# Router in one sweep and experts written out, with a shared index tile, in a gated cross-attention block

## The chip, the cores and the metric

One core of a Trainium2 chip runs the kernel. The metric is device time in microseconds; the profile is of one execution.

## The reference, cut to what matters

The block works on x of 8 streams x 512 tokens x 256 numbers (4096 tokens). Four residual steps follow each other: an mLSTM cross-attention, a mixture of eight experts, a retrieval step over the context, and two layers of local attention. The change is in the second:

```python
xn = layernorm(x)                                   # 4096 tokens of 256
probs = softmax(xn @ gate_w.T)                      # 8 experts
order = argsort(-probs); csum = cumsum(sorted probs)
k_idx = first position where csum >= 0.9            # the token's experts: those up to it
R = p_sorted - rank  (rank 1..8), -1e9 where not chosen
keep = the 512 tokens of highest R for each expert  # capacity 4096 / 8
scores = where(chosen & keep, probs, 0)
h = gelu(xn @ w1[e].T)                              # 256 -> 256
y = sum over e of scores[:, e] * (h @ w2[e].T)
x = x + tanh(g_ffn[0]) * y
```

## The kernel before, in words

`program` runs phases in order: normalize, scan, mlstm, **router**, routing, **expert**, retrieval, layer. Each phase is a block in which every engine has its own instruction stream, with semaphores between them, and it ends when all engines are through. `Ring` hands out the eight PSUM banks in a fixed order of groups; `take` makes TensorE wait until the bank's last content has been moved, `ready` and `moved` are the waits for a filled and for an emptied bank. `hold` is a wait on GpSimd or VectorE that also counts itself.

**Router (`router_phase`, L738).** A loop of two turns, four streams of 512 tokens in each. SP loads the gate weights (L778), then x of each stream (L782; in the second turn once the stream's old rows have been normalized). VectorE takes the statistics of four streams (L724, L727), GpSimd makes the factors (L733, L735), VectorE normalizes four streams into `row` (L817). TensorE transposes each stream (eight transposes, L881), ScalarE copies each bank of four out (L861), TensorE then multiplies with the gate weights, eight columns wide (L888, stream after stream, after all transposes of the turn), and VectorE copies the logits (L823). Over the 128 values a partition holds per turn (16 tokens x 8 experts) follow the softmax (L826 to L832, the exponential on ScalarE, L863), the pairwise order of the experts of each token over 16 x 8 x 8 = 1024 elements (L836 to L839: greater, equal, equal times a triangle, the sum), the reductions that give rank and preceding probability (L840 to L842), and the small steps that end in the priorities `K.R` (L851). As soon as the probabilities are there, ScalarE's queue stores the rows with them to memory (L866).

**Routing.** A search for each expert's threshold, then lists of tokens, which end as indices in `K.idx`; TensorE computes the retrieval's scores beside it.

**Experts (`expert_phase`, L1106).** A loop of two turns of four experts. For each, GpSimd copies the expert's indices to a tile of its own (L1168) and gathers 512 rows with four indirect transfers (L1171). TensorE transposes them (L1244), multiplies with w1 (L1253) and, after ScalarE's Gelu (L1206), with w2 (L1262). In the ring's order a step holds the transposes of expert k, the hidden layer of k-1, the output of k-2. VectorE scales y with the gate's share (L1228). GpSimd then copies the indices again (L1156) and adds the rows to x in memory with four indirect transfers that accumulate (L1160). In the second turn GpSimd alternates: adds of the expert of the turn before, gathers of this turn's, and a wait for the landing of those adds; at the end adds follow adds, each set after the landing of the last. SP loads w1 and w2 (L1148, L1149): of four experts at once, of the others when the buffer has been used.

## Time and profile before

| | before |
|---|---|
| median of 3 runs | 2052.1 us (2048.98 to 2053.27) |
| the profiled execution: time, span | 2057.56 us, 2055.8 us |
| TensorE busy in the span | 1649.6 us (80%) |
| VectorE | 1290.6 us (63%) |
| ScalarE | 893.4 us (43%) |
| GpSimd | 809.6 us (39%) |
| HBM | 53 GB/s over the span |

The shares are means over all phases. Most of the span, from about 600 us on, is the layer phase, in which TensorE is the busy engine. The phases of the change lie between 226 us and 543 us; what limits them is read from windows and the timeline of these stretches, not from the shares.

### The profile page before, as it was taken

The page shows a single profiled execution, that of the slowest core. Times are in us where ns is not written, and L with a number is a line of the kernel's source. Part 1 is how long each engine was busy: PE and PEld are TensorE (multiplying, and loading weights), DVE is VectorE, ACT ScalarE, POOL GpSimd, SP SyncE. Part 2 cuts the span into 40 slices and gives each one's busy share as a digit, 9 for nine tenths or more (in the row PEclk, how much of TensorE's full clock was granted, in tenths as well). Part 3 has the DMA queues.
Part 4 walks back from the last instruction along what each step waited for, and adds up shares of the span by engine and source line. Part 5 has one row for each costly group of instructions (what it writes and reads, how often), then busy time and mean ns, then how long its engine had stood idle before and what let it go on. Part 6 is the DMA issues. An engine that isn't in the chain of part 4 may idle for free.

```text
span 2055.8 us, 34331 instructions
## 1 busy us (share of the span) xinstructions
PE 1649.6 (80%) x10467; PEld 1322.5 (64%) x10467; DVE 1290.6 (63%) x3558; ACT 893.4 (43%) x2340; POOL 809.6 (39%) x715
## 2 busy tenths in 40 slices
PE   7598237766268889889898988889798898989888
PEld 3488235544246668668666866766686686668667
DVE  7378467611267765865775685577658657756855
ACT  2444003021155733743482473257337434824732
POOL 5167310067347521630551263055216305512630
PEclk9765557888689999999999999989999999999999
DMA  5434420064462001000000100400010000001001
GB/s 164 115 121 129 134 84 1 1 155 70 115 204 67 22 21 43 22 11 32 23 22 22 43 22 11 139 12 22 21 43 22 11 32 23 22 21 43 22 11 52
DMA packets 108292, 110.59 MB, mean 54 GB/s; under 512 B 16668, under 2 KB 103440, under 8 KB 108080
## 3 DMA queue, kind: packets, MB, share of 16 engines
q1 hardware_dynamic: 74992, 74.17, 11.9%
q10 hardware_dynamic: 26944, 25.32, 3.7%
q0 software_dynamic: 6144, 8.52, 2.5%
q8 instruction: 102, 1.67, 0.3%
q14 instruction: 110, 0.90, 0.1%
HBM read 68.92 MB, written 39.08 MB: 53 GB/s over the span
## 4 chain that ended last, share of the span: by engine, by line
PE 48%; DVE 11%; issue 6%; ACT 4%; SPq 0%; DMA 0%; ACTq 0%; DVEq 0%; POOL 0%; POOLq 0%
PE layer_bank L124 10%; PE layer_bank L125 10%; PE layer_bank L126 10%; PE layer_bank L2152 4%; PE layer_bank L2139 4%; PE layer_bank L2125 4%; ACT layer_scores L1973 3%; PE layer_bank L2048 2%; DVE layer_o L1795 1%; DVE layer_o L1796 1%; PE layer_bank L2032 1%; PE layer_bank L2066 1%; DVE layer_ss L1757 1%; DVE layer_scores L1725 1%; PE layer_bank L2076 1%
## 5 line engine op out<-in xcount | busy, mean ns | idle before, releaser
L1658 POOL TENSOR_TENSOR layer_along_t<-layer_along_t,layer_scores 128x1024 f32<-128x1024 f32 x64 | 174.0, 2720 | 344.0 <-DVE layer_scores L1726 339.0
L1973 ACT ACTIVATE layer_scores<-layer_scores,layer_nmax 128x256 f32<-128x256 f32 (+1 forms) x512 | 240.2, 475 | 63.0 <-DVE layer_nmax L1822 63.0
L1822 DVE CUSTOM_DVE_ANT_0 layer_scores<-layer_bank,layer_mask 128x256 f32<-128x256 f32 (+1 forms) x512 | 169.1, 386 | 50.4 <-PE layer_bank L2125 45.2
L124 PE MATMUL layer_bank<-layer_wqkv_high,layer_hT 128*128 128x512 f32 x384 | 159.0, 414 | 33.9 <-DVE layer_wqkv_low_r L1711 23.9
L2139 PE MATMUL layer_bank<-keep_ident,layer_scores 128*128 128x128 f32 x896 | 134.9, 292 | 50.8 <-DVE layer_o L1796 24.0
L2004 ACT ACTIVATE layer_scores<-layer_bank,layer_b_g 128x512 f32<-128x512 f32 x96 | 66.0, 688 | 245.9 <-PE layer_bank L126 245.9
L2139 PEld LDWEIGHTS layer_bank<-keep_ident,layer_scores 128*128 128x128 f32 x896 | 100.9, 146 | 94.6 <-issue 35.1
L1677 POOL TENSOR_TENSOR layer_scores<-layer_scores,layer_rden 128x256 f32<-128x256 f32 (+1 forms) x128 | 103.2, 828 | 133.3 <-DVE layer_rden L1769 133.3
L125 PE MATMUL layer_bank<-layer_wqkv_low_r,layer_hT 128*128 128x512 f32 x384 | 153.9, 401 | 0.0
L126 PE MATMUL layer_bank<-layer_wqkv_high,layer_oT 128*128 128x512 f32 x384 | 153.6, 400 | 0.0
L124 PE MATMUL layer_bank<-layer_hT,layer_w_high 128*128 128x512 f32 (+1 forms) x352 | 140.2, 398 | 14.7 <-DVE layer_oT L1810 14.7
L2125 PE MATMUL layer_bank<-layer_qkT 64*128 64x256 f32 (+1 forms) x1024 | 139.9, 394 | 11.4 <-DVE layer_scores L1726 6.1
L125 PE MATMUL layer_bank<-layer_oT,layer_w_high 128*128 128x512 f32 (+1 forms) x352 | 140.1, 398 | 0.0
L126 PE MATMUL layer_bank<-layer_hT,layer_w_low_r 128*128 128x512 f32 (+1 forms) x352 | 139.2, 396 | 0.0
L1680 POOL TENSOR_TENSOR layer_scores<-layer_scores,layer_rden 128x1024 f32<-128x1024 f32 x64 | 121.3, 1895 | 37.9 <-DVE layer_rden L1769 37.9
L1955 ACT ACTIVATE layer_scores<-layer_bank 128x512 f32<-128x512 f32 x128 | 75.7, 600 | 131.7 <-PE layer_bank L126 131.3
L2152 PE MATMUL layer_bank<-layer_probsT,layer_v 128*64 128x128 f32 (+1 forms) x1280 | 132.2, 341 | 0.0
L1724 DVE TENSOR_TENSOR layer_along_t<-layer_bank,layer_along 128x512 f32<-128x512 f32 x128 | 84.7, 662 | 59.9 <-ACT layer_scores L1955 38.4
L124 PE MATMUL layer_bank<-layer_w_high,layer_qkT_r 128*128 128x256 f32 x320 | 95.6, 299 | 18.3 <-DVE layer_qkT_r L1853 18.3
L2152 PEld LDWEIGHTS layer_bank<-layer_probsT,layer_v 128*64 128x64 f32 x1280 | 80.9, 144 | 43.2 <-issue 19.3
L2125 PEld LDWEIGHTS layer_bank<-layer_qkT 64*128 64x128 f32 x1024 | 82.1, 196 | 40.8 <-issue 17.3
L124 PEld LDWEIGHTS layer_bank<-layer_wqkv_high,layer_hT 128*128 128x128 f32 x384 | 74.0, 193 | 51.0 <-issue 28.8
(333 smaller groups left out, 4408.9 us busy)
## 6 DMA issues: line engine op xcount, KB each, us to landing
layer_y<-y SPq DMA_DIRECT2D x18, 512.0 KB, 3.8
mlstm_m<-running_max SPq DMA_DIRECT2D x16, 512.0 KB, 6.7
layer_along_t<-x SPq DMA_DIRECT2D x16, 512.0 KB, 4.5
y<-layer_o ACTq DMA_DIRECT2D x16, 512.0 KB, 3.9
out<-layer_along_t ACTq DMA_DIRECT2D x16, 512.0 KB, 4.5
expert_rows<-router_row ACTq DMA_DIRECT2D x8, 528.0 KB, 4.6
first_ctx<-ctx SPq DMA_DIRECT2D x8, 512.0 KB, 8.8
nrm_x<-x SPq DMA_DIRECT2D x8, 512.0 KB, 9.0
```

Of the source, the lines that this page charges most:

```text
L124: nc.tensor.matmul(out, wh, dh, start=start, stop=False)
L125: nc.tensor.matmul(out, wh, dl, start=False, stop=False)
L126: return nc.tensor.matmul(out, wl, dh, start=False, stop=stop)
L1658: nc.gpsimd.tensor_tensor(T1[i][:], T1[i][:], T2[i], ALU.add).then_inc(*roped.up())
L1677: ins = nc.gpsimd.tensor_tensor(x, x, share.broadcast_to([P, 2, (i + 1) * P]), ALU.mult)
L1680: ins = nc.gpsimd.tensor_tensor(x, x, rden[u % RB][:].unsqueeze(2).broadcast_to([P, NT, 2 * P]), ALU.mult)
L1724: nc.vector.tensor_tensor(T1[b][:, heads, :], x, wide(At[:, i, c, :].unsqueeze(1), [P, LH, LD]), ALU.mult)
L1822: ins = nc.vector.tensor_tensor_reduce(SM[k % RB][:, c, own, :], psum[:, own, :], mask[:, own, :], -1.0, 3.0e38, ALU.add, ALU.min, nmax[k ...
L1973: ins = nc.scalar.activation(x, x, ACT.Exp, bias=nmax[k % RB][:, c:c + 1], scale=-1.0, accum_out=den[k % RB][:, c:c + 1])
L2125: mm = nc.tensor.matmul(banks[b][:, (i * 2 + a) * P:(i * 2 + 2) * P], QKT[s][part, pair, w * P:(w + 1) * P], QKT[s][part, PAIRS_H + pair, ...
L2139: mm = nc.tensor.transpose(bank[:, (2 * i + a) * P:(2 * i + a + 1) * P], SM[u % RB][:, 2 * b + i, a, :], K.ident[:])
L2152: mm = nc.tensor.matmul(bank[b * LD:(b + 1) * LD, first * P:last * P], V[s][:, j, 2 * pair + b, :], part, start=(n == 0), stop=(n == len(b ...
```

## The change

The router's loop is gone. All eight streams have buffers of their own; SP loads x of stream 0 first, then the gate weights, then the rest. VectorE measures one stream ahead of the one it normalizes. TensorE transposes stream b and then makes the logits of stream b-1. The steps from the maximum on are done once, over 256 and 2048 elements. The order of the experts is found by fourteen narrow comparisons into a cleared tile `ahead`: greater-or-equal against the experts with a lower index, greater against those with a higher one. SP, not ScalarE, stores the rows.

The experts' loop is gone too. Weights of all eight experts have buffers and are loaded at once. GpSimd takes the indices from `K.idx` directly, without copies; it gathers for four experts, and then goes add e, gather e+4. Before the adds of expert e it waits for the landing of those of e-1. TensorE's and ScalarE's steps now hold the output of k-2 first, then the hidden layer of k-1, then the transposes of k.

The semaphores for the arrival of x are shared by router and retrieval (16, then 32 counts), and an unused semaphore of the layer phase is dropped.

```diff
             def _(sp):
-                sp.dma_start(gw[:], A["gate_wT"]...).then_inc(w_in, 16)
-                with sp.Fori(0, TURNS) as t:
-                    for s in streams:
-                        sp.wait_ge(*normed.prev(t, NT * (s + 1)))
-                        sp.dma_start(X[s][:], xb[t * FOUR + s]).then_inc(x_in[s].sem, 16)
+                for b in range(B):
+                    sp.dma_start(X[b][:], xb[b]).then_inc(x_in[b], 16)
+                    if b == 0:
+                        sp.dma_start(gw[:], A["gate_wT"]...).then_inc(w_in, 16)
...
+                sp.wait_ge(rows_ready, 1)
+                for b in range(B):
+                    sp.dma_start(gb[b], XG[b]).then_inc(stored, 16)
                 sp.wait_ge(dummies, 32)
+                sp.wait_ge(stored, 16 * B)
...
             def _(pool):
                 nc.gpsimd.memset(zero[:], 0.0).then_inc(zeroed, 1)
+                nc.gpsimd.memset(ahead[:], 0.0).then_inc(cleared, 1)
...
             def _(v):
+                measure(0)
+                for b in range(B):
+                    if b + 1 < B:
+                        measure(b + 1)
+                    normalize(b)
+                for b in range(B):
+                    logits(b)
...
-                    nc.vector.tensor_tensor(gt[:], other, own, ALU.is_gt).then_inc(*step.up())
-                    then(nc.vector.tensor_tensor(eq[:], other, own, ALU.is_equal))
-                    then(nc.vector.tensor_tensor(eq[:], eq[:], tri[:]..., ALU.mult))
-                    then(nc.vector.tensor_tensor(gt[:], gt[:], eq[:], ALU.add))
+                for e in range(E_):
+                    own = lambda n: prob[:, :, e:e + 1].broadcast_to([P, T8, n])
+                    if e:
+                        nc.vector.tensor_tensor(ahead[:, :, e, 0:e], prob[:, :, 0:e], own(e), ALU.is_ge).then_inc(ordered, 1)
+                    if e + 1 < E_:
+                        nc.vector.tensor_tensor(ahead[:, :, e, e + 1:E_], prob[:, :, e + 1:E_], own(E_ - 1 - e), ALU.is_gt).then_inc(ordered, 1)
...
             def _(pe):
+                for b in range(B + 1):
+                    if b < B:
+                        pe.wait_ge(normed, NT * (b + 1))
...
+                            mm = nc.tensor.transpose(bank[:, i * P:(i + 1) * P], XG[b][:, i, k * P:(k + 1) * P], K.ident[:])
+                    if b:
+                        c = b - 1
+                        pe.wait_ge(*ring.moved(0, ("xT", c, KD - 1)))
...
+                            mm = nc.tensor.matmul(bank[:, i * E_:(i + 1) * E_], XT[c % RING][:, k, i * P:(i + 1) * P], gw[:, k, :],
...
@@ expert_phase @@
-                        sp.wait_ge(*ring.used(t, ("y", s, SLOTS // 2 - 1)))
+                for e in range(E_):
+                    sp.dma_start(W1[e][:], w1[e]).then_inc(w_in[e], 16)
+                    sp.dma_start(W2[e][:], w2[e]).then_inc(w_in[e], 16)
...
+                def gather(e):
+                    if e >= FOUR:
+                        hold(pool, K.pool_passed, *ring.ready(0, ("xT", e - FOUR, KD - 1)))
+                        hold(pool, K.pool_passed, share, e - FOUR + 1)
+                    for i in range(SLOTS):
+                        pool.indirect_dma_start(GX[e % FOUR][:, i, :], None, K.xg_d[:, :],
+                                                bass.IndirectOffsetOnAxis(ap=K.idx[:, e, i:i + 1], axis=0)).then_inc(rows_in[e], 16)
+                def add_rows(e):
+                    if e:
+                        hold(pool, K.pool_passed, added[e - 1], 16 * SLOTS)
+                    for i in range(SLOTS):
+                        if i % 2 == 0:
+                            hold(pool, K.pool_passed, *ring.moved(0, ("y", e, i // 2)))
+                        pool.indirect_dma_start(K.x2_d[:, :], bass.IndirectOffsetOnAxis(ap=K.idx[:, e, i:i + 1], axis=0),
+                                                Y[e % FOUR][:, i, :], None, compute_op=ALU.add).then_inc(added[e], 16)
+                for e in range(FOUR):
+                    gather(e)
+                for e in range(E_):
+                    add_rows(e)
+                    if has(e + FOUR):
+                        gather(e + FOUR)
+                pool.wait_ge(added[E_ - 1], 16 * SLOTS)
...
-            groups += [(("xT", k, i), "S") for i in range(KD) if has(k)]
-            groups += [(("hT", k - 1, i), "S") for i in range(KF) if has(k - 1)]
-            groups += [(("y", k - 2, i), "V") for i in range(SLOTS // 2) if has(k - 2)]
+            groups += [(("y", k - 2, i), "V") for i in range(SLOTS // 2) if has(k - 2)]
+            groups += [(("hT", k - 1, i), "S") for i in range(KF) if has(k - 1)]
+            groups += [(("xT", k, i), "S") for i in range(KD) if has(k)]
```

## Rows read from the trace of the kernel before

**Rows 1.** Windows: us; busy (x) of PE, PEld, DVE, ACT, POOL; clock, DMA, GB/s.

```profile
306.00:410.80 104.80, 77.88 (x486) 56.14 (x486) 73.77 (x176) 23.50 (x32) 9.14 (x27) 0.79 0.03 1
410.80:543.30 132.50, 71.36 (x256) 48.53 (x256) 15.96 (x40) 24.01 (x37) 84.72 (x80) 0.77 0.50 96
```

**Rows 2.** Timeline, router's first turn: start, us, engine, line, operation, [idle before].

```profile
226.30 0.38 SPq L778 DMA_DIRECT2D router_gate_w<-gate_wT  x1
...
227.06 17.00 SPq L782 DMA_DIRECT2D router_x<-x  x8
...
230.97 1.41 DVE L724 BATCH_NORM_STATS2 router_halves<-router_x 128x6 f32<-128x256 f32 x4 [13.91 <-DMA router_x<-x]
...
238.26 5.24 DVE L817 TENSOR_SCALAR router_row<-router_x,router_stats,router_rstd 128x256 f32<-128x256 f32 x16
```

**Rows 3.** Timeline, router: copies of transposes (ScalarE) and of logits (VectorE).

```profile
250.89 0.19 DVE L823 COPY router_logits<-router_bank 128x32 f32<-128x32 f32 x1 [1.59 <-PE router_bank L888]
...
277.67 0.60 ACT L861 ACTIVATE router_xT<-router_bank 128x512 f32<-128x512 f32 x1 [0.26 <-PE router_bank L881]
...
293.13 0.19 DVE L823 COPY router_logits<-router_bank 128x32 f32<-128x32 f32 x1 [3.22 <-PE router_bank L888]
```

**Rows 4.** Windows inside the router, and one of the stage ahead of it.

```profile
246.00:249.00 3.00, 3.00 (x29) 3.00 (x28) 0.19 (x1) 0.39 (x1) 0.00 (x0) 1.00 0.98 317
...
286.00:293.00 7.00, 7.00 (x34) 6.99 (x33) 0.38 (x2) 0.00 (x0) 0.00 (x0) 0.50 0.00 0
...
142.00:172.00 30.00, 27.69 (x197) 25.55 (x199) 26.75 (x46) 14.15 (x48) 24.62 (x13) 0.50 0.61 177
```

**Rows 5.** Timeline, VectorE: comparisons, the router's last row, one of 256 elements.

```profile
295.27 1.23 DVE L836 TENSOR_TENSOR router_greater<-router_row 128x1024 f32<-128x1024 f32 x1
...
296.42 1.22 DVE L837 TENSOR_TENSOR router_equal<-router_row 128x1024 f32<-128x1024 f32 x1
...
305.35 0.38 DVE L851 TENSOR_TENSOR second_priorities<-router_priority,router_selected 128x128 f32 x1
...
356.23 0.42 DVE L1004 TENSOR_TENSOR route_gtm<-second_priorities,route_T 128x256 f32<-128x256 f32 x1
```

**Rows 6.** Stores of the second turn: timeline; GB/s from 295, slices of 0.2 us.

```profile
295.41 3.41 ACTq L866 DMA_DIRECT2D expert_rows<-router_row  x4
...
GB/s 0 0 0 0 0 0 79 343 370 354 343 264 385 385 338 349 354 338 306 370 364 364 344 343 327 348 354 364 359 354 338 370 364 343 354 343 370 227 5 0
```

**Rows 7.** Timeline, the experts' start: GpSimd and TensorE.

```profile
416.18 0.94 POOL L1171 DMA_INDIRECT expert_rows<-expert_rows,expert_gather_idx  x1 [0.30 <-issue]
...
422.65 1.97 PE L1244 MATMUL expert_bank<-keep_ident,expert_rows 128*128 128x128 f32 x8 [16.91 <-DMA expert_rows<-expert_rows,expert_gather_idx]
...
426.62 4.51 PE L1253 MATMUL expert_bank<-expert_xT,expert_w 128*128 128x512 f32 x8
...
435.28 3.62 PE L1262 MATMUL expert_bank<-expert_w,expert_hT 128*128 128x256 f32 x16
...
438.96 1.65 POOL L1160 DMA_INDIRECT x<-expert_y,expert_add_idx  x1 [4.40 <-DVE expert_y L1228]
```

**Rows 8.** Timeline of GpSimd alone: adds, gathers and copies of indices.

```profile
444.64 1.55 POOL L1160 DMA_INDIRECT x<-expert_y,expert_add_idx  x1 [0.30 <-issue]
...
447.27 1.04 POOL L1171 DMA_INDIRECT expert_rows<-expert_rows,expert_gather_idx  x1 [0.87 <-POOL expert_gather_idx L1168]
...
451.16 0.96 POOL L1171 DMA_INDIRECT expert_rows<-expert_rows,expert_gather_idx  x1 [0.30 <-issue]
...
453.26 1.63 POOL L1160 DMA_INDIRECT x<-expert_y,expert_add_idx  x1 [0.94 <-DVE expert_y L1228]
```

**Rows 9.** Timeline, GpSimd's last adds.

```profile
516.51 0.19 POOL L1156 COPY expert_add_idx<-second_slot_tokens 128x4 int32<-128x4 int32 x1 [2.47 <-DMA x<-expert_y,expert_add_idx]
...
517.60 1.57 POOL L1160 DMA_INDIRECT x<-expert_y,expert_add_idx  x1 [0.90 <-POOL expert_add_idx L1156]
...
533.89 1.55 POOL L1160 DMA_INDIRECT x<-expert_y,expert_add_idx  x1 [0.30 <-issue]
```

More of the change, by code:

```diff
@@ L753, in router_phase @@
-        vare, rstd = ([R.sb(f"{n}{s}", [NT]) for s in streams] for n in ("vare", "rstd"))
-        lg, zz, ex, rank, prec, sel, q = (R.sb(n, [T4, E_]) for n in "logits shifted exps rank before selected priority".split())
-        mx, sm, rc = (R.sb(n, [T4]) for n in "max sum inverse".split())
-        gt, eq, bp = (R.sb(n, [T4, E_, E_]) for n in "greater equal before_by".split())
+        X = [R.sb(f"x{b}", [NT, D]) for b in range(B)]
+        rows = R.sb("row", [T8, ROW])
+        XG = [rows[:, b * NT:(b + 1) * NT, :] for b in range(B)]
@@ new lines, in router_phase @@
+        XT = [R.sb(f"xT{i}", [KD, S]) for i in range(RING)]
+        halves = [R.sb(f"halves{b}", [NT, 6]) for b in range(B)]
+        stats = [R.sb(f"stats{b}", [NT, 2]) for b in range(B)]
+        vare, rstd = ([R.sb(f"{n}{b}", [NT]) for b in range(B)] for n in ("vare", "rstd"))
+        lg, zz, ex, rank, prec, sel, q = (R.sb(n, [T8, E_]) for n in "logits shifted exps rank before selected priority".split())
+        mx, sm, rc = (R.sb(n, [T8]) for n in "max sum inverse".split())
+        ahead, bp = (R.sb(n, [T8, E_, E_]) for n in "ahead before_by".split())
@@ new lines, in _, with then, measure, normalize @@
+                credit(v, ring.emptied["V"])
+                def then(ins):
+                    ins.then_inc(*step.up())
+                    v.wait_ge(*step.now(0))
+                def measure(b):
+                    v.wait_ge(x_in[b], K.arrivals[0])
+                    layernorm_stats(nc, v, 0, K, X[b], halves[b], stats[b], step, stat)
+                def normalize(b):
+                    v.wait_ge(rs, b + 1)
+                    for i in range(NT):
+                        nc.vector.tensor_scalar(XG[b][:, i, 0:D], X[b][:, i, :], stats[b][:, i, 0:1], rstd[b][:, i:i + 1],
+                                                ALU.subtract, ALU.mult).then_inc(normed, 1)
@@ new lines, in _ @@
+                v.wait_ge(*ring.moved(0, ("logits", B - 1)))
+                over = lambda x: x[:].unsqueeze(2).broadcast_to([P, T8, E_])
+                pairs = lambda x: x.broadcast_to([P, T8, E_, E_])
+                then(nc.vector.tensor_reduce(mx[:], lg[:], AX, ALU.max))
+                nc.vector.tensor_tensor(zz[:], lg[:], over(mx), ALU.subtract).then_inc(shifted, 1)
+                v.wait_ge(expd, 1)
+                then(nc.vector.tensor_reduce(sm[:], ex[:], AX, ALU.add))
+                then(nc.vector.reciprocal(rc[:], sm[:]))
@@ L868, in _ @@
-                for s in streams:
-                    act.wait_ge(*stored[s].at(TURNS, 0))
+                credit(act, ring.emptied["S"])
+                for b in range(B):
+                    if b >= RING:
+                        act.wait_ge(*ring.ready(0, ("logits", b - RING)))
+                    for k in range(KD):
+                        act.wait_ge(*ring.ready(0, ("xT", b, k)))
+                        nc.scalar.activation(XT[b % RING][:, k, :], ring.bank(("xT", b, k))[:], ACT.Copy).then_inc(*ring.out(("xT", b, k)))
@@ L1281, in retrieval_phase @@
         g_in, tgs = R.sem("g_in"), R.sem("tanh_ready")
-        x_in = [R.sem(f"x_in{b}") for b in range(B)]
+        x_in = K.arrived
         y_out, x_out = [R.sem(f"y_out{i}") for i in range(RING)], R.sem("x_out")
@@ L2211, in program @@
                 with second.stack:
+                    K.arrived, K.arrivals = [second.sem(f"arrived{b}") for b in range(B)], [16, 32]
                     K.R = second.sb("priorities", [E_, B, NT])
```

329 lines of the change are left out of this document (116 added, 213 removed).

## The prediction

> **What bounds the kernel now.** I read the windows by stage first, since the change touches only two stages of a span of 2055.8 us and the page's averages hide them. The router lasts from 226.3 to 305.7 [rows 2, 5] and the experts' stage from 410.8 to 543.3, where GpSimd is busy 84.7 us of 132.5 and no other engine more [rows 1]. Each is a chain of waits, so I read both in order of time.
>
> Router, per turn of four streams: VectorE measures, then normalizes four streams (238.26 - 230.97 = 7.29 us, then 5.24), TensorE transposes and multiplies, VectorE waits for it and runs a long tail alone, and nothing of the next turn begins before the tail is over [rows 2, 3, 5]. Two turns put two tails in line. Experts: the reader is to see that GpSimd issues one indirect transfer after another, nearly without pause, from 412 to 535 [rows 7 to 9]. Its queue is the bound there.
>
> **Router, front.** The x load goes ahead of the gate weights: 227.06 - 226.30 = 0.76 us, so the first measurement starts at 230.2 instead of 230.97 [rows 2]. A stream then costs VectorE 7.29/4 = 1.82 to measure and 5.24/4 = 1.31 to normalize, in the order m0 m1 n0 m2 n1: n0 ends at 235.2, n1 at 238.3. VectorE would be through with all eight at 230.2 + 8 x 3.13 = 255.3. GpSimd's clearing of `ahead` stands before its first factor; taken at VectorE's price for 2048 elements (2.3, below) it has cover while the first x is loading, some 4 us.
>
> TensorE now runs T0, T1, L0, T2, L1 ... T7, L6, L7 (T: eight transposes, L: the multiplications for the logits). What it costs hangs on its clock. At half clock (0.50 granted, 1.2 GHz) T is twice the 0.86 us from one copy by ScalarE to the next, 1.71; L is 3.41 (idle 3.22 and the copy's 0.19). At full clock (2.4 GHz) L is 1.78 [rows 3]. In the kernel before, the clock is 1.00 while L follows a solid run of transposes, and then falls to 0.50 within the L's although TensorE is busy for all 7.00 us of the window; and from 142 to 172 it stays at 0.50 with TensorE busy 27.7 of 30 us [rows 4]. So a busy TensorE isn't enough; solid transposes brought the clock, the L's lost it. The new order breaks up the solid runs. I take half clock throughout: T + L = 5.12 us, more than VectorE's 3.13, so TensorE sets the pace: 238.3 + 7 x 5.12 + 3.41 = 277.6, and 277.8 with the last copy. The bound on the other side is full clock (a rival below). Waits on ScalarE's copies are covered, as L(b-1) comes a whole T after its own transposes.
>
> **Router, tail.** All of it is now once, over 256 and 2048 elements instead of twice over 128 and 1024. A tensor_tensor of 256 takes 0.42, of 1024 1.23: 1.04 ns an element and 0.16 us fixed; without a wait between them the next starts 1.15 after (295.27 to 296.42), so 0.08 of the fixed part is hidden [rows 5]. Softmax: six steps of some 0.42 with the hop to ScalarE, 2.6 (maximum to probabilities); rows ready at 280.4. Fourteen comparisons have 8 x 7 x 32 = 1792 elements: 1.87 + 14 x 0.08 = 2.9 us (4.1 if nothing of the fixed part is hidden), in place of four passes of 1.23 in each turn, 9.8. Then reduce, product, reduce at 2.3 each, and six small ones, 2.4: 12.2 us after rows ready, 292.6.
>
> **What takes the tail's place.** The eight stores of the rows moved from ScalarE's queue to SP's, all behind rows ready, and the stage ends when they have landed. Four stores issued at 295.41 move 2.16 MB from 296.25 to 302.6, some 340 GB/s [rows 6]. Eight take twice 6.35 = 12.7, with 0.9 ahead and about 0.4 for the hop and the landing: 14.0, against VectorE's 12.2. So the stores come last, 280.4 + 14.0 = 294.4. SP's queue has only the two stores of zeros ahead of them, long issued. Before, the stage's last VectorE instruction ended at 305.73 [rows 5]. **Router: -11.3 us** (bounds: 277.6 can't be passed by more than a few idle hops, +3; full clock, -18).
>
> **Experts, start.** The index copies of GpSimd go. From the end of an add to the next gather there are now 447.27 - 446.19 = 1.08 us with a copy in it, against 0.30 between two gathers: 0.78 for each gather stream; from a gather's end (452.12) to the next add (453.26) 1.14 against 0.30: 0.84 for each add stream [rows 8]. Expert 0's fourth gather thus starts near 415.4 instead of 416.18, and GpSimd's sixteen gathers end at 415.4 + 12 x 1.25 + 0.95 = 431.4.
> SP now issues sixteen weight loads (4.2 MB) without waiting, where it issued eight. Under the first eight, expert 0's rows landed 6.4 us after their last issue (422.6 against 416.18) [rows 7]; I carry 6.4 over to expert 1: 415.4 + 5.0 + 6.4 = 426.8. It has no price as long as y of expert 0 needs only rows 0 and 1, which is what the new order does: T0 421.8 to 423.8, with ScalarE's copies 424.4, hidden layer 4.4 us (eight matmuls from 426.62 took 4.51) to 428.8, T1 to 430.8, then y and its scaling. Before, y's first half, its scaling and the hop took 438.96 - 435.28 = 3.7. So the first add is at 434.5 instead of 438.96 [rows 7]: **-4.5** (bounds: -7.3, when GpSimd is free; 0, if the rows land as late as the order before needed them).
>
> **Experts, the rest.** Now GpSimd goes add 0, gather 4, add 1, gather 5 ... Four times add and gather save 0.78 + 0.84 each: **-6.5**. The last three adds wait for the landing of the one before (idle 2.47, unchanged, as the wait stays) and then lose the copy and its 0.90: 1.09 becomes 0.3, three times: **-2.4** [rows 8, 9]. Add 7 ends at 522.0 instead of 535.44. What is late next is no engine: y of expert 7 needs gather 7, which ends near 485 (434.5 and four periods of 453.26 - 438.96 - 1.62 = 12.7), and TensorE needs some 15 us behind it, while GpSimd comes to add 7 at 515. The weight loads ahead of time are worth nothing else. **Experts: -13.4 us.**
>
> Routing, retrieval (it only counts its arrivals from 16 on) and the layers are unchanged. Sum: -11.3 - 13.4 = **-24.7 us**. The profiled execution took 2057.56 (span 2055.8), 5.5 over the median 2052.1; in such a run I expect 2032.9, and for the median 2052.1 - 24.7 = **2027.4**.
>
> **Rivals.**
> Full clock in the router's sweep. For it: TensorE never pauses after 238, and the clock is at 1.00 in part of the first turn. Against it: rows 4. VectorE would set the pace: 255.3 + T 0.9 + two L 3.6 = 259.8, with copy, softmax and stores 276.4, 18.0 less than 294.4: 2009.4. The Trainium skill (TensorE: Matmul & The Clock Gate, "What's actually happening") has it that the default is throttled and activity releases the throttle; read plainly it says 2009.4 here, but this trace shows 7 us of unbroken activity at 0.50. Chance 0.14; half of such runs may get only a part of it.
> The copies weren't what kept GpSimd. If the 1.1 us gaps come with changing from adds to gathers and stay, only the start's 4.5 is left of 13.4: 2036.3. For it: the idle behind a copy (0.90) is longer than the copy (0.19) [rows 9]. Against it: two gathers of one expert stand 0.30 apart. Chance 0.13.
> Slower. Routing, between the two, has TensorE busy 77.9 of 104.8 us at a mean clock of 0.79 [rows 1]. If the shifted start left it at half clock throughout, its work would be 77.9 x 0.79 / 0.50 = 123 us: 45 more, of which 27 has idle time as cover, so 18 to 45 on the path. It decides the sign from 24.7; at 32 the time is 2059. Against it: the stage begins at 0.50 before as well and gets its clock back by itself. Chance 0.03.
> The forecast has the remaining 0.70: the term that differs between it and the first rival is the one that I am least sure of.
>
> **How the numbers follow.** About 0.2% (4 us) can be told from no change. The forecast's own spread is 2019 to 2034 (first add, hops, some clock in routing). The range reaches up past the second rival's 2036.3 and down to part of the first: 2012 to 2037; outside are most of the full-clock case and the slower one, some 0.2. Faster 0.95, same 0.02, slower 0.03.
>
> **What would show it.** In the profile after: clock 0.50 in the sweep and logits copies bunched behind TensorE until about 277; one tail; the last store landing after VectorE's last instruction of the router; no copies on GpSimd, 0.3 us between its transfers also where adds and gathers meet, first add near 434.5 after the router's shift is taken out. I am wrong if the sweep ends near 260, if gaps of 1 us remain on GpSimd, or if the routing stage's length moves by more than some 4 us.

## The result, and the profile after

The kernel after takes 2032.76 us (median of 4 runs, 2025.34 to 2034.42) against 2052.68 for the kernel before on the same chip (4 runs): a ratio of 0.9893, 95% interval [0.9867, 0.9919], so 1.1% faster. The ratio is that of the means, which lie 22 us apart, with an interval of 17 to 27; the two medians lie 19.9 apart. All ratios of this document are taken from fast executions; two of the eight of e6_wide_compare took 2469 and 3954 us, for a reason that isn't known, and are left out of its ratio.

| | before | after |
|---|---|---|
| the profiled execution: time, span | 2057.56, 2055.8 us | 2034.42, 2032.7 us |
| TensorE busy | 1649.6 us (80%) | 1657.4 us (82%) |
| VectorE | 1290.6 us (63%) | 1285.0 us (63%) |
| ScalarE | 893.4 us (43%) | 888.8 us (44%) |
| GpSimd | 809.6 us (39%) | 808.0 us (40%) |

Cut at the first instruction of each stage (SP's load of x; GpSimd's first memset of the routing stage; SP's load of g; SP's first load of the retrieval stage), the profiles give the stage lengths below, in us. Each kernel was profiled twice.

| | router | routing | experts | all the rest |
|---|---|---|---|---|
| before | 79.71 | 104.80 | 132.48 | 1738.8 |
| before, second profile | 80.33 | 100.16 | 133.18 | 1744.0 |
| after | 70.60 | 99.65 | 120.71 | 1741.7 |
| after, second profile | 69.78 | 100.86 | 120.50 | 1735.1 |

The two changed stages lost 9.1 and 11.8 us in the first pair of profiles, 10.6 and 12.7 in the second: 20.9 and 23.2 together, on either side of the timed 22. The first profile of the kernel after has something that no other profile of this router shows: SP took 1.48 us for the load of the gate weights, where it took 0.50 in all others. The six other profiles whose router is exactly that of the kernel after (e11, e1, e4, e7, e8, e9) have 69.7 to 69.9 us for the stage, 0.8 less than 70.60, so its usual saving is nearer to 9.9. The windows of the three stages, which answer to [rows 1] (us; busy (x) of PE, PEld, DVE, ACT, POOL; clock, DMA, GB/s):

```profile
226.98:297.60 70.62, 40.88 (x192) 40.01 (x192) 39.34 (x132) 9.97 (x17) 12.86 (x19) 0.50 0.42 136
297.60:397.20 99.60, 73.44 (x486) 53.11 (x486) 73.66 (x176) 23.26 (x32) 8.96 (x27) 0.83 0.03 1
397.20:517.90 120.70, 69.46 (x256) 46.55 (x256) 15.74 (x40) 19.52 (x34) 81.25 (x64) 0.78 0.55 106
```

The reader is to see the 0.50 in the first line: TensorE had half clock (1.2 of 2.4 GHz) through the whole router. Windows inside the sweep show it beside a TensorE that is never idle in the first, second and fourth (they answer to [rows 4]):

```profile
241.00:246.00 5.00, 5.00 (x26) 5.00 (x25) 4.71 (x21) 1.19 (x2) 2.15 (x4) 0.50 0.80 262
246.00:256.00 10.00, 10.00 (x49) 9.70 (x47) 9.25 (x38) 2.39 (x4) 4.18 (x7) 0.50 0.00 0
256.00:273.00 17.00, 15.84 (x76) 15.73 (x76) 1.99 (x10) 3.91 (x7) 0.00 (x0) 0.50 0.00 1
273.00:280.00 7.00, 7.00 (x34) 6.96 (x33) 0.19 (x1) 0.86 (x2) 0.00 (x0) 0.50 0.00 0
```

The timeline of the router after, against [rows 2, 3, 5, 6] (start, us, engine, line, operation, [idle before]):

```profile
231.25 1.41 DVE L724 BATCH_NORM_STATS2 router_halves<-router_x 128x6 f32<-128x256 f32 x4 [13.49 <-DMA router_x<-x]
...
239.95 1.97 PE L884 MATMUL router_bank<-keep_ident,router_row 128*128 128x128 f32 x8 [1.12 <-DVE router_row L814]
...
257.04 0.38 DVE L820 COPY router_logits<-router_bank 128x32 f32<-128x32 f32 x3
257.27 1.12 PE L884 MATMUL router_bank<-keep_ident,router_row 128*128 128x128 f32 x4 [1.16 <-DVE router_logits L820]
...
273.22 6.83 PE L892 MATMUL router_bank<-router_gate_w,router_xT 128*128 128x8 f32 x32
...
280.09 0.19 DVE L820 COPY router_logits<-router_bank 128x32 f32<-128x32 f32 x1 [3.22 <-PE router_bank L892]
...
282.97 8.92 SPq L783 DMA_DIRECT2D expert_rows<-router_row  x8
...
294.72 0.59 DVE L858 TENSOR_TENSOR second_priorities<-router_priority,router_selected 128x256 f32<-128x256 f32 x1
297.65 0.07 DVE L969 MEMSET route_T<- 128x8 f32 x1 [2.34 <-PEq L771]
```

Read from the top: the second stream's transposes begin 13.0 us into the stage, TensorE then works with one hole (1.16 us at 257) until 280.05, rows are ready at 282.97, VectorE is through at 295.31, and the next stage begins only at 297.6, when the eight stores have landed.

The experts' stage after, against [rows 7 to 9]; TensorE's and GpSimd's lines of the timeline:

```profile
408.45 1.97 PE L1246 MATMUL expert_bank<-keep_ident,expert_rows 128*128 128x128 f32 x8 [16.30 <-DMA expert_rows<-expert_rows,second_slot_tokens]
411.15 5.75 PE L1239 MATMUL expert_bank<-expert_xT,expert_w 128*128 128x512 f32 x8 [0.73 <-issue]
416.73 1.04 PE L1246 MATMUL expert_bank<-keep_ident,expert_rows 128*128 128x128 f32 x8
417.60 3.70 PE L1229 MATMUL expert_bank<-expert_w,expert_hT 128*128 128x256 f32 x16
...
417.13 0.94 POOL L1154 DMA_INDIRECT expert_rows<-expert_rows,second_slot_tokens  x1 [0.30 <-issue]
421.40 1.64 POOL L1164 DMA_INDIRECT x<-expert_y,second_slot_tokens  x1 [3.33 <-DVE expert_y L1210]
...
434.04 1.63 POOL L1164 DMA_INDIRECT x<-expert_y,second_slot_tokens  x1 [0.30 <-issue]
...
482.35 1.55 POOL L1164 DMA_INDIRECT x<-expert_y,second_slot_tokens  x1 [3.12 <-DMA x<-expert_y,second_slot_tokens]
```

The stage starts at 397.23. Expert 0's rows are in 11.2 us later, GpSimd has issued its sixteen gathers at 418.07 and then waits 3.33 us for expert 0's output; from there its gaps are 0.30 (also where gathers and adds meet) until the last three experts, where it waits 3.1 us for the landing of the adds before.

### The profile page after: what moved, and what is told of

It is laid out like the page before. It is cut to its first block, busy times and chain, and to the rows that moved or that the text cites. A ratio compares the mean times of both kernels' runs of the same rounds, so it can differ in the third digit from the quotient of the medians.

```text
span 2032.7 us, 33930 instructions
## 1 busy us (share of the span) xinstructions
PE 1657.4 (82%) x10467; PEld 1331.6 (66%) x10467; DVE 1285.0 (63%) x3550; ACT 888.8 (44%) x2336; POOL 808.0 (40%) x698
## 4 chain that ended last, share of the span: by engine, by line
PE 50%; DVE 11%; issue 5%; ACT 4%; DMA 0%; ACTq 0%; DVEq 0%; POOL 0%; POOLq 0%; SPq 0%; PEldq 0%
PE layer_bank L124 11%; PE layer_bank L125 11%; PE layer_bank L126 11%; PE layer_bank L2134 4%; PE layer_bank L2121 4%; PE layer_bank L2107 4%; ACT layer_scores L1955 3%; PE layer_bank L2030 2%; DVE layer_o L1777 1%; DVE layer_o L1778 1%; PE layer_bank L2048 1%; PE layer_bank L2014 1%; DVE layer_ss L1739 1%; PE layer_bank L2058 1%; DVE layer_along_t L1706 1%
## 5 line engine op out<-in xcount | busy, mean ns | idle before, releaser
L2107 PE MATMUL layer_bank<-layer_qkT 64*128 64x256 f32 (+1 forms) x1024 | 140.8, 396 | 11.2 <-DVE layer_scores L1708 6.1
```

What stands on the lines that cost most here:

```text
L2107: mm = nc.tensor.matmul(banks[b][:, (i * 2 + a) * P:(i * 2 + 2) * P], QKT[s][part, pair, w * P:(w + 1) * P], QKT[s][part, PAIRS_H + pair, ...
```

## The experiments

Stage lengths come from each run's profile, as above. The time before the router and behind the experts moves from execution to execution in kernels that don't touch it (1733 to 1747 us together in all the profiles but the last), and so does routing (99.3 to 104.8), so the stages tell more than the total.

**One part alone (e1_old_experts, e2_old_router).** The kernel after with `expert_phase` of before, and the kernel after with `router_phase` of before (and its single arrival count).

> The new router with the experts' stage of the kernel before. Theory (the two parts add, each acts in its own stage): router 70.6 us as in the changed kernel, experts 132.5 as before, so about 9 us faster than before, ratio 0.9955, routing's own 5 us apart. Rival (routing became 5 us shorter because the new router hands over to it at another moment): then routing measures near 100 us here too, and the ratio is near 0.993.

> The old router with the new experts' stage. Theory: router 79.7, experts 120.7 us, so about 12 us faster than before, ratio 0.994. Rival (the shorter experts' stage is an effect of what comes ahead of it): it stays above 128 us here.

Measured: the new router alone 0.9948 [0.9929, 0.9967] (router 69.81, experts 131.57), the new experts alone 0.9941 [0.9919, 0.9963] (router 79.65, experts 120.82). The two ratios, -0.52% and -0.59%, add up to -1.11%, which is the -1.07% of the whole within the intervals. Each stage has its length of before, within 1 us, where its code is that of before: neither half is seen to give anything to the other. Routing took 101.8 and 101.4.

**The order of the work in the router (e3_blocks).** Four streams are transposed, then their four logits are made, and so again. VectorE's order goes with it: it measures four streams and then normalizes four, where the kernel after measures one stream ahead.

```diff
-                for b in range(B + 1):
-                    if b < B:
+                for h, c in [(h, c) for h in range(0, B, RING) for c in range(2 * RING)]:
+                    b = h + c
+                    if c < RING:
                         pe.wait_ge(normed, NT * (b + 1))
...
-                    if b:
-                        c = b - 1
+                    else:
+                        c = b - RING
...
-                measure(0)
-                for b in range(B):
-                    if b + 1 < B:
-                        measure(b + 1)
-                    normalize(b)
+                for h in range(0, B, RING):
+                    for b in range(h, h + RING):
+                        measure(b)
+                    for b in range(h, h + RING):
+                        normalize(b)
```

> The changed kernel with only the order of the router's sweep changed: two blocks of four streams, in each all transposes, then all logits; one tail as in the changed kernel. Theory (TensorE sets the sweep's pace, and short runs of transposes between the logits keep it at half clock; solid runs bring the full clock for a part): the clock reaches 1.00 in each block, the last logits come 7 to 9 us earlier than 53.1 us after the stage's start, and the router takes 62 to 64 us in place of 70.6. Rival (the chip's clock in the sweep has nothing to do with the order): clock 0.50 throughout, and the router at 70.6 or longer, since VectorE measures four streams before the first transpose can begin (+3 to 4).

The windows over the blocks in this kernel:

```profile
236.00:249.00 13.00, 13.00 (x93) 13.00 (x92) 12.42 (x51) 4.35 (x8) 5.15 (x8) 0.76 0.21 68
249.00:254.00 5.00, 5.00 (x34) 5.00 (x34) 2.67 (x12) 3.15 (x6) 0.00 (x0) 0.69 0.00 0
254.00:264.00 10.00, 9.36 (x67) 9.26 (x65) 1.14 (x5) 1.11 (x3) 0.00 (x0) 0.75 0.00 0
```

Shorter windows of the same stretch, two in each block's multiplications:

```profile
240.00:244.00 4.00, 4.00 (x39) 4.00 (x37) 3.56 (x18) 1.23 (x3) 2.48 (x4) 1.00 0.00 0
246.00:248.00 2.00, 2.00 (x11) 2.00 (x10) 2.00 (x9) 0.00 (x0) 1.35 (x2) 0.50 0.04 8
254.00:258.00 4.00, 4.00 (x39) 4.00 (x37) 0.38 (x2) 1.11 (x3) 0.00 (x0) 1.00 0.00 0
260.00:263.00 3.00, 3.00 (x15) 3.00 (x16) 0.18 (x1) 0.00 (x0) 0.00 (x0) 0.50 0.00 0
```

TensorE's timeline:

```profile
235.07 5.32 PE L885 MATMUL router_bank<-keep_ident,router_row 128*128 128x128 f32 x32 [39.19 <-DVE router_row L814]
240.22 9.07 PE L893 MATMUL router_bank<-router_gate_w,router_xT 128*128 128x8 f32 x64
249.14 5.12 PE L885 MATMUL router_bank<-keep_ident,router_row 128*128 128x128 f32 x32
254.09 9.27 PE L893 MATMUL router_bank<-router_gate_w,router_xT 128*128 128x8 f32 x64
```

All 192 instructions take 28.3 us (235.07 to 263.36), where the stream-wise order takes 40.1 (239.95 to 280.05) for 184 of them, without the first stream's transposes. The clock is granted in part (0.76, 0.69, 0.75) where it was 0.50 throughout: it rises during each run of 32 transposes (0.89 from 238 to 240, 0.98 from 252 to 254), stands at 1.00 behind them and is back at 0.50 before the 64 multiplications behind it are through, although TensorE is busy all the while. That is what the prediction read from [rows 4], and it is no accident of one execution: all nine profiles with the stream-wise order (both of the kernel after, e1, and e4 to e9) have 0.50 over 38 or 39 us of the sweep, with TensorE busy for all but 1.2 us. The stage is 59.57 us long, 10.2 shorter than the usual 69.8 (11.0 against the first profile), which is more than the 7 to 9 expected. Of the 11.8 us on TensorE 1.2 are the hole at 257, which the block order does not have; the rest goes with the clock. So it was half clock, brought by the order, that held the sweep at 5.0 us a stream. Whether TensorE's own order does it alone isn't separated from VectorE's, which changed with it. The timing is less clear than this profile: 0.9884 [0.9854, 0.9914], median 2028.8. The profiled execution was the fastest of the four (2017.96; the others 2026.7 to 2032.7), and what clock the router had in those three isn't known. That the block order gains as much on average isn't shown.

**The index copies (e4_copies).** GpSimd copies the indices before each gather and add stream again.

```diff
+                    nc.gpsimd.tensor_copy(ig[e][:], K.idx[:, e, :]).then_inc(copied, 1)
+                    hold(pool, K.pool_passed, copied, e + 1)
                     for i in range(SLOTS):
...
-                                                bass.IndirectOffsetOnAxis(ap=K.idx[:, e, i:i + 1], axis=0)).then_inc(rows_in[e], 16)
+                                                bass.IndirectOffsetOnAxis(ap=ig[e][:, i:i + 1], axis=0)).then_inc(rows_in[e], 16)
```
(and the same for the adds)

> The changed kernel with the copies of the indices on GpSimd put back, one ahead of each expert's gathers and one ahead of its adds. Theory (GpSimd's queue is the bound, and a copy costs it 0.78 and 0.84 us): the period from add to add over the first five experts goes from 12.65 to 14.3 us, that of the last ones up by 0.4; the first sixteen gathers end 3 us later, which fills the 3.3 us that GpSimd waited for the first y; experts' stage 120.7 + 6.5 + 1.4 = 128.6. Rival (the pauses came with changing between adds and gathers in a loop, not with the copies): 120.7, no change.

Measured: 0.9921 [0.9891, 0.9951], experts 128.74. GpSimd's timeline where adds give way to gathers, gathers to adds, and at the end:

```profile
428.50 0.77 POOL L1155 COPY expert_gather_idx<-second_slot_tokens 128x4 int32<-128x4 int32 x1
430.11 1.04 POOL L1158 DMA_INDIRECT expert_rows<-expert_rows,expert_gather_idx  x1 [0.83 <-POOL expert_gather_idx L1155]
...
436.07 1.63 POOL L1170 DMA_INDIRECT x<-expert_y,expert_add_idx  x1 [0.91 <-POOL expert_add_idx L1165]
...
488.37 0.19 POOL L1165 COPY expert_add_idx<-second_slot_tokens 128x4 int32<-128x4 int32 x1 [2.35 <-DMA x<-expert_y,expert_add_idx]
...
499.23 0.19 POOL L1165 COPY expert_add_idx<-second_slot_tokens 128x4 int32<-128x4 int32 x1 [2.33 <-DMA x<-expert_y,expert_add_idx]
500.29 1.57 POOL L1170 DMA_INDIRECT x<-expert_y,expert_add_idx  x1 [0.88 <-POOL expert_add_idx L1165]
```

The period of an add and a gather is 14.24 us again, against 12.65 after and 14.30 before. The copies cost 8.0 us of the stage: 6.3 in the four periods, 0.3 at the first add, 1.3 at the last three and their wait. Those ahead of the first sixteen gathers cost next to nothing, as they fill the 3.33 us that GpSimd otherwise waits for expert 0's output. The rival that the gaps come from changing the kind of transfer is out: without copies they are 0.30 there.

**What ends the router (e5_early_rows, e6_wide_compare).** In the first, SP stores the normalized columns as they come:

```diff
-                sp.wait_ge(rows_ready, 1)
                 for b in range(B):
-                    sp.dma_start(gb[b], XG[b]).then_inc(stored, 16)
+                    sp.wait_ge(normed, NT * (b + 1))
+                    sp.dma_start(gb[b][:, :, 0:D], XG[b][:, :, 0:D]).then_inc(stored, 16)
+                sp.wait_ge(rows_ready, 1)
+                sp.dma_start(K.xg_d[0:N, D:ROW].rearrange("(t p) d -> p t d", p=P), rows[:, :, D:ROW]).then_inc(stored, 16)
```

In the second, four wide passes replace the fourteen comparisons:

```diff
-                for e in range(E_):
...
+                nc.vector.tensor_tensor(ahead[:], other, own, ALU.is_gt).then_inc(*step.up())
+                then(nc.vector.tensor_tensor(bp[:], other, own, ALU.is_equal))
+                then(nc.vector.tensor_tensor(bp[:], bp[:], tri[:].unsqueeze(1).broadcast_to([P, T8, E_, E_]), ALU.mult))
+                then(nc.vector.tensor_tensor(ahead[:], ahead[:], bp[:], ALU.add))
```

> The kernel after, but SP stores the 256 normalized columns of each stream as soon as it is normalized, and only the eight columns of probabilities behind rows ready, in one transfer. The theory of the prediction (the stores of the rows end the router's stage, with 9 us of issue and data behind rows ready) expects VectorE's tail to end the stage: it ended 2.3 us ahead of the stores, so the router goes from 70.6 to about 68.4 us, and nothing else changes. Rival 1: the 2.3 us between VectorE's last instruction and the next stage are a hand-over that is always there, then the router stays at 70.6. Rival 2: the one transfer of probabilities is 4096 pieces of 32 bytes; if such a piece costs more than 50 ns on its engine (256 pieces on each of 16 engines against the 12.4 us of VectorE's tail), it ends later than the whole rows did, and the router takes more than 70.6.

> The kernel after, with four passes over 2048 elements (greater, equal, product with the triangle, sum) in place of the fourteen narrow comparisons. By 1.04 ns an element and 0.16 us each, these are 4 x 2.29 = 9.2 us against the 2.97 that the fourteen took. The theory (VectorE's tail lies beside the stores, which end 2.3 us later) expects +6.2 us on VectorE of which 2.3 is hidden: the router goes from 70.6 to some 74.6. Rival 1: the 2.3 us are a hand-over behind VectorE, then all of 6.2 shows, 76.8. Rival 2: the tail is hidden behind something else, then 70.6.

The end of the router and the start of routing in the timeline of e5, and then of e6:

```profile
286.40 0.60 DVE L860 TENSOR_TENSOR second_priorities<-router_priority,router_selected 128x256 f32<-128x256 f32 x1
287.28 0.20 POOL L947 MEMSET route_ones<- 128x128 f32 x1 [39.90 <-POOLq L771]
```

```profile
280.24 2.29 DVE L847 TENSOR_TENSOR router_ahead<-router_row 128x2048 f32<-128x2048 f32 x1
...
298.16 0.59 DVE L860 TENSOR_TENSOR second_priorities<-router_priority,router_selected 128x256 f32<-128x256 f32 x1
299.04 0.21 POOL L947 MEMSET route_ones<- 128x128 f32 x1 [46.08 <-POOLq L772]
```

Router 67.80 and 74.27 us, against the usual 69.8 (70.60 in the first profile; both of these had the gate weights' load at 0.50 us): 2.0 less and 4.5 more. In both, routing begins 0.3 us behind VectorE's last instruction, where the kernel after has 2.3: the stores did end the stage, and without them, or with a longer tail, VectorE does. The four wide passes take 9.2 us (280.24 to 289.42) against 3.0 for the fourteen narrow ones, 6.2 more, of which 2.0 had cover beside the stores. The new comparisons are thus worth some 4 us in this kernel. Timed: 0.9892 [0.9861, 0.9924] and 0.9935 [0.991, 0.996]; the 2.0 us of the first can't be told from the 0.9893 of the kernel after.

**The order in the experts (e7_old_order).** Transposes of k, hidden k-1, output k-2 on all three engines, as before:

```diff
-            groups += [(("y", k - 2, i), "V") for i in range(SLOTS // 2) if has(k - 2)]
-            groups += [(("hT", k - 1, i), "S") for i in range(KF) if has(k - 1)]
             groups += [(("xT", k, i), "S") for i in range(KD) if has(k)]
+            groups += [(("hT", k - 1, i), "S") for i in range(KF) if has(k - 1)]
+            groups += [(("y", k - 2, i), "V") for i in range(SLOTS // 2) if has(k - 2)]
```

> The kernel after, with the experts' steps in the order of before on TensorE, ScalarE and VectorE (transposes of k, then hidden k-1, then output k-2). The theory (the new order lets the output of expert 0 go ahead of the transposes of expert 2 and the hidden layer of expert 1, 1.0 + 3.6 us on TensorE) expects the first add to start 4.5 us later, at 28.7 us into the stage instead of 24.2, and, as GpSimd's queue passes it on, the stage to take about 125.2 instead of 120.7. Rival: GpSimd, free at 20.9, and the landing of rows set the first add and the order of TensorE's work is worth nothing; then 24.2 and 120.7.

TensorE's timeline, and GpSimd's first add:

```profile
411.17 1.97 PE L1227 MATMUL expert_bank<-keep_ident,expert_rows 128*128 128x128 f32 x8 [2.83 <-DMA expert_rows<-expert_rows,second_slot_tokens]
412.93 5.68 PE L1236 MATMUL expert_bank<-expert_xT,expert_w 128*128 128x512 f32 x8
...
422.76 3.62 PE L1245 MATMUL expert_bank<-expert_w,expert_hT 128*128 128x256 f32 x16
```

```profile
426.48 1.64 POOL L1164 DMA_INDIRECT x<-expert_y,second_slot_tokens  x1 [10.45 <-DVE expert_y L1213]
```

The first add comes 31.3 us into the stage, 7.1 later than after and not 4.5 (and 3.1 later than in the kernel before, 28.15): besides the transposes of expert 2 and the hidden layer of expert 1, expert 0's hidden layer now stands behind expert 1's transposes, whose rows are late (2.83 idle). The stage is 128.60 us long, 7.9 more, and not 4.5. At the first add the new order is worth 7.1 us in this kernel, the missing copies 0.3 (e4).

**The weights (e8_weights_late, e9_rows_first).** The last eight weight loads wait for the rows of expert 3; in the other run, all but the two of expert 0 wait for its rows.

```diff
                 for e in range(E_):
+                    if e == 1:
+                        sp.wait_ge(rows_in[0], 16 * SLOTS)
                     sp.dma_start(W1[e][:], w1[e]).then_inc(w_in[e], 16)
```
(this is the second; the first has `e == FOUR` and `rows_in[FOUR - 1]`)

> The kernel after, with the last eight weight loads (2.1 MB) held back until the rows of expert 3 have landed. The prediction gave the weight loads no price. By that theory the first add stays at 24.2 us into the stage (within 0.5). Rival: in the trace after, TensorE works without a break from the landing of expert 0's rows (11.2 us into the stage, 6.6 after their fourth gather) up to the output of expert 0, while the transfers run at 340 to 370 GB/s; if it is the weights ahead of them that hold the rows up, these land 2 to 4 us earlier and the first add starts up to 3.3 us earlier, at about 21 to 22, and the stage takes 117.5 to 119.

> The kernel after, with all weight loads but the two of expert 0 held back until expert 0's rows have landed. The prediction gave the weights no price for the first add. Holding back the last eight moved expert 1's rows by 3.1 us but expert 0's not at all (11.2 us into the stage in both, 5.7 behind the end of their fourth gather), and the first add stayed. If the first eight loads (2.1 MB, some 6 us of transfers) are what expert 0's rows stand behind, the rows land at about 8.0 (2.4 behind their fourth gather, as expert 1's rows did), and TensorE's unbroken work from there brings the first add to 21.2, as early as GpSimd is free: the stage takes 117.7 in place of 120.7. Rival: the landing of expert 0's rows is set by something else (the first gathers are slow by themselves), then 11.2, 24.2 and 120.7 stay.

With the last eight held back, expert 0's rows still come at 11.2 and the first add at 24.3 us (stage 120.73), though expert 1's rows come 3.1 us earlier. With fourteen held back (stage start 394.57), TensorE's first transposes and GpSimd's first add:

```profile
402.25 1.97 PE L1248 MATMUL expert_bank<-keep_ident,expert_rows 128*128 128x128 f32 x8 [12.47 <-DMA expert_rows<-expert_rows,second_slot_tokens]
```

```profile
415.92 1.64 POOL L1166 DMA_INDIRECT x<-expert_y,second_slot_tokens  x1 [0.52 <-issue]
```

Rows at 7.7 us, first add at 21.35, right behind the sixteen gathers, and the stage 117.92 us: 2.8 less. The first weights did delay expert 0's rows, and everything behind them. Two runs of each can't show this in the time (0.9875 [0.9812, 0.9938], 0.9856 [0.9778, 0.9934]).

**Both kernels again (e10_before_again, e11_after_again).**

> The kernel before, unchanged, for a second profile. In the first profiles the routing stage took 104.8 us in the kernel before (clock 0.79) and 99.65 in the kernel after (0.83), a difference that the prediction did not have; the kernels with one half of the change had 101.8 and 101.4. If the change is its cause, routing takes about 104.8 again here; if it varies from execution to execution with the granted clock, it may come out anywhere from 99 to 105. Router 79.7 and experts 132.5 are expected within 1 us.

> The kernel after, unchanged, for a second profile. Router 70.6 and experts 120.7 are expected within 1 us; routing 99.65 again if it belongs to the kernel, anywhere from 99 to 105 if it varies with the granted clock.

Router, experts and routing are in the table at the top. Routing was 100.16 us for the kernel before and 100.86 for the kernel after: the 5.15 us by which it differed in the first profiles isn't the change's.

**Together (b3_all).** Blocks, early rows, late weights, and the gathers spread over five gaps:

```diff
+                after = {0: [(4, range(4))], 1: [(5, range(3))], 2: [(5, range(3, 4)), (6, range(2))],
+                         3: [(6, range(2, 4)), (7, range(1))], 4: [(7, range(1, 4))]}
                 for e in range(E_):
                     add_rows(e)
-                    if has(e + FOUR):
-                        gather(e + FOUR)
+                    for g, parts in after.get(e, []):
+                        gather(g, parts)
```

> All that the runs so far point to, put together on the kernel after: the router's work in two blocks of four streams (59.6 us in place of 70.6), the normalized columns stored at once and only the probabilities behind rows ready (2.8 us less, if VectorE's tail still ends last), the weights of experts 1 to 7 held back until expert 0's rows are in (2.8 less), and one new edit, the sixteen later gathers spread as 4, 3, 3, 3, 3 over five gaps between the adds instead of four times 4, so that one more wait for the landing of the adds (3.1 us, idle) is covered. Expected: router 57, experts 115 with periods of 12.6, 11.4, 11.4, 11.4, 11.4, 10.3, 10.3 between first adds; in all some 19 us less than the kernel after, a ratio of about 0.980 to the kernel before. Rivals: three gathers (3.75 us) don't cover the landing, then the periods are longer and nothing is won by the spreading (experts 118); the stores of one block disturb the loads and copies of the other, then the router stays at 59.6 or more.

Measured: 2014.64 us (6 runs, 2007.19 to 2025.8), 0.9799 [0.9762, 0.9836]. The experts take 114.96 us, with periods of 12.65, 11.4 four times, 10.3 and 10.2: three gathers cover the landing. The router takes 62.84, not 57. Windows over its blocks, and TensorE's timeline:

```profile
236.00:249.00 13.00, 13.00 (x79) 13.00 (x78) 11.88 (x51) 2.41 (x5) 5.14 (x8) 0.63 0.82 265
249.00:254.00 5.00, 5.00 (x25) 5.00 (x26) 0.19 (x1) 2.60 (x5) 0.00 (x0) 0.50 0.51 161
254.00:266.00 12.00, 12.00 (x74) 12.00 (x72) 0.57 (x3) 1.98 (x4) 0.00 (x0) 0.64 0.00 0
```

```profile
238.06 11.28 PE L895 MATMUL router_bank<-router_gate_w,router_xT 128*128 128x8 f32 x64
```

VectorE's tail ends the stage here too (rows ready at 269.5, routing at 282.1: 12.6 us), but the blocks had less clock (0.63, 0.50, 0.64) and took 34.6 us, 6.3 more than in e3. The clock rises behind the transposes here too (1.00 from 238 to 240, 0.94 from 256 to 258), but is back at 0.50 sooner, from 242 and from 258 on. Whether the stores beside them did that, or the blocks get more clock in one execution and less in another, is open: neither kernel was profiled twice.

## Why the prediction came out as it did

The sum was -24.7 us with 2027.4 as the time; measured were -22 between the means (-19.9 between the medians) and 2032.8, inside the range and inside the forecast's own spread, 5.4 above its middle. The mechanism was right in the main in both stages. One wait was left out (the banks that hold logits), one reason was wrong (the weights' price, which the sum had in it unseen), and the sizes that were off are those of the router's sweep and ends, of the first add, and most of all of the last three adds.

**Router, -11.3 forecast, -9.1 and -10.6 measured.** From the stage's start, the forecast had 68.1 us (294.4 - 226.3); the profile has 70.6. Of the 2.5 us:
- The start was 1.0 late: the first measurement at 4.3 instead of 3.9, and VectorE waited 0.41 for the second x, which stood behind a gate weights' load of 1.48 us. Nearly all of this belongs to the one execution: in e1, e4, e7 and e9, where that load takes 0.50, the first measurement is at 3.9 to 4.0 and the second stream's transposes begin at 12.1 to 12.3, where the forecast had 12.0.
- The sweep was forecast as 7 x 5.12 + 3.41 = 39.3 us and took 40.1. The pitch was 5.01 us, but the prediction missed a wait: "Waits on ScalarE's copies are covered" is true, but it left out VectorE's copies of the logits. VectorE does them behind all normalizing. Halfway through the fifth stream's transposes TensorE needs the bank in which the first stream's logits still lie, and stands for 1.2 us (the line at 257.27). It was half hidden by the slightly better pitch.
- Ends: 2.9 instead of 2.8 to rows ready, and 14.6 instead of 14.0 for the stores; the forecast set its end against VectorE's last instruction before (305.73), the measurement is to the next stage's first (306.0), 0.3.
- Right were half clock (0.50 everywhere), the tail on VectorE (12.3 for 12.2), the fourteen comparisons (3.0 for 2.9) and that the stores come last; e5 and e6 show the last by moving either side.

The rival of full clock had 0.14, and the trace speaks against it: TensorE was busy without a hole from 241 to 256 at 0.50. The rule of the Trainium skill (TensorE: Matmul & The Clock Gate, "What's actually happening") that activity releases the throttle gave 2009.4 if read plainly; the trace does not agree for this order of work, and e3's agrees in part, for the same instructions in another order. The fourteen comparisons took 3.0 us, so they show about half of the 0.16 us that a row has ahead of its first element. The Trainium skill (VectorE: DVE Perf Modes, "The TRN2 errata — SBUF-src ops pay a fixed extra latency per instruction") has a fixed cost for each instruction, by which the estimate was 4.1 us. For independent instructions back to back the trace shows less.

**Experts, -13.4 forecast, -11.8 and -12.7 measured.**
- First add: -4.5 forecast, -4.0 measured (28.15 to 24.17). But the reason given was incomplete. The prediction said that the weights have "no price as long as y of expert 0 needs only rows 0 and 1". Rows 0 are where the chain begins, and they did stand behind the weights: e9 frees 2.8 us there. That didn't show in the sum, as the 6.4 us of landing carried over from [rows 7] had those loads in it (forecast 11.0 us into the stage, measured 11.2). So the sum came out near without its reason being right. The other 0.25 us is small ends: expert 0's hidden layer took 5.75 us at a granted clock of 0.62 instead of 4.4, but expert 1's transposes 1.0 instead of 2.0 with the clock at 1.00, and the two nearly cancel. e7 shows that without the new order the first add would come 7.1 us later; the prediction had no term for the order alone.
- Four periods: -6.5 forecast, -6.6 measured (57.19 to 50.61). e4 puts the copies back and loses 6.3 of it.
- The last three adds: -2.4 forecast, -1.3 measured. This is the term that was mis-sized most. The landing wait of 2.47 us was read before a copy; an add itself, without the copy, starts 3.1 us behind the add before. The copy and its 0.90 were 1.09 us of 3.56, of which only 0.45 went. In e4 the wait before the copy is back at 2.3 to 2.4.
- That the weight loads ahead of time "are worth nothing else" is borne out by e8 for the last eight: held back, they leave the stage at 120.73 us.

**Outside the sum.** Routing was 5.15 us shorter in the first pair of profiles and the rest 3 longer; the second pair (100.16 and 100.86; 1744.0 and 1735.1) shows both to be scatter. The prediction's test, that it is wrong if the routing stage moves by more than some 4 us, was too narrow for one pair of profiles: by it the first pair speaks against a theory that e10 and e11 uphold.

## What to carry to other kernels

Small instructions ahead of a transfer on the queue that bounds the stage are worth their whole duration and both gaps where that queue is never idle, and less where it waits anyway: eight pairs of them cost 8 us here, 6.3 of it in the four full periods, which adding up the queue foresaw within 0.2 us; at each of the last three adds only 0.45 of 1.09 us went. After serializing tails are merged, ask what the merged stage ends with: here the stores, and they could start early since only 8 of 264 columns were late (2.0 us). The transfers that feed the first link of a chain should be issued ahead of those that are needed later (2.8 us for two lines), and a landing wait is filled by as little work as it is long: three gathers did what four did.

## What was not expected of the hardware

TensorE in a sweep that alternates eight transposes with sixteen 8-column multiplications kept 0.50 for 40 us with next to no idle time, and the same instructions in blocks of 32 and 64 had between 0.50 and 0.76, and not the same in two profiles of such kernels (28.3 and 34.6 us). GpSimd's wait for the landing of an indirect add costs 2.3 to 2.5 us when a copy follows and 3.1 when the next indirect transfer does. And the store of the probabilities in e5, 4096 pieces of 32 bytes, moved at some 55 GB/s and not at 340, but is so small that it has landed in 4.5 us (DMA issues of e5 from 269 to 287: KB each, median us from issue to landing):

```profile
expert_rows<-router_row SPq DMA_DIRECT2D x1, 128.0 KB, 4.5
```

Storing the few late columns apart paid here, with 12 us of VectorE's work beside it; how little would be enough no run shows.
